# A four-layer kernel on eight cores: the scan of layer 1 on split operands, with its turned directions sent through DRAM

## The chip, the cores and the metric

One Trainium2 chip, all eight cores, in two dies of four. Two cores share an image: each computes it whole (its 1024 positions, handed to the odd core in reverse order) and stores the first 512 positions of the result; the last layer is worked out for these alone. No core talks to another. The metric is the device time in microseconds (us) of the slowest core. The engines are TensorE (PE, with its weight loads as PEld), VectorE (DVE), ScalarE (ACT), GpSimd (POOL) and SyncE (SP, which only issues DMAs); each runs its own list of instructions in order, and they wait for one another on semaphores.

## What is computed

x is (4, 96, 32, 32). Four layers follow each other: layer 0 is a product of pooled channels, layer 1 a selective scan in four directions with convolutions behind it, layers 2 and 3 are attention without softmax and a quantized feed-forward. The change lies in layer 1, of which this is the part that matters (E = 192 channels, N = 16 states, L = 1024 positions):

```
xf = xi.reshape(Bs, E, L)
xt = jnp.swapaxes(xi, 2, 3).reshape(Bs, E, L)
xs = jnp.stack([xf, xf[..., ::-1], xt, xt[..., ::-1]], axis=1)
dbc = jnp.einsum('bkcl,krc->bkrl', xs, x_proj_w)
dlt, b, c = (dbc[:, :, :R], dbc[:, :, R:R + N], dbc[:, :, R + N:])
...
phi = jnp.exp(-jnp.cumsum(dA, axis=3))
h = phi * jnp.cumsum(dbx / (phi + 1e-12), axis=3)
y = jnp.einsum('bkdln,bknl->bkdl', h, c) + Ds[None, :, :, None]
...
ys = (y1 + y2 + y3 + y4).reshape(Bs, E, Hs, Ws)
```

y1 and y2 are the natural directions (forward, backward), y3 and y4 the turned ones, which read the image column by column and whose result has to be put back in natural order. The sum goes through a layer norm over E, is multiplied with the gate z, and enters two convolutions (c1, c2).

## The kernel before, in words

With the given inputs dA is so small that phi is 1 to the last bit; a flag computed on the chip says so, and the kernel then runs `flat_scan` (otherwise `full_scan`, which doesn't run here). With phi = 1 the scan is a masked product: in each of NCH = 8 chunks of 128 positions y = (mask * (B'C))'V + C'H, where V = dlt * x (tile VT), B and C are 16 rows for each direction, and H is the state that enters the chunk (tile HS). B'C is called the gram.

Order of layer 1:

- `layer1_in`: input projection, 3x3 convolution (TensorE for one half of the channels; ScalarE, GpSimd and VectorE for the other), then the projection to B and dt (`pa`) and to C (`pb`). ScalarE and VectorE put them into T_b and T_c: 128 partitions, 32 for each of the four directions (natural forward, natural backward, turned forward, turned backward), 16 of them B or C. In `before`, T_c is two tiles, each zero outside its own 64 partitions (GpSimd's two memsets, L1823), and T_b is copied twice by ScalarE with a mask of its forward or backward partitions into T_bp (L1069). So a gram can contract over all 128 partitions.
- The turn loop, 16 turns (8 natural chunks, 8 turned ones): TensorE transposes (L676) and projects dt (L681); ScalarE copies (L1073) and takes the exponential (L1078); VectorE copies (L1448, odd turns) and multiplies dlt with x (`vt_product`, L1418). Between them VectorE writes the two halves of T_c (L1455 in turn 2, L1457 in turn 6). TensorE may be two turns ahead of the copies.
- The states, 7 steps for both ends at once (L713, L1087, L1472), with the gate matmuls (L693) between them.
- `flat_scan`: chunk by chunk, TensorE makes both directions' grams with f32 operands (L728: two matmuls, 256 columns, natural and turned side by side), VectorE masks them (L1482), TensorE makes the turned result as channels by positions (L752, L753) and the natural one as positions by channels (L759 to L761). ScalarE copies the turned result into natural order (L1107, L1108), and at the end TensorE turns and adds it to the natural rows in PSUM (L767, L768). VectorE works off small setup steps (`prepare`) between the maskings.
- Layer norm by rows (L1503 to L1527 on VectorE, L1138 to L1146 on ScalarE), six idle matmuls, transposes back (`from_rows`, L811 and L812), three idle matmuls, then c1 (L819, L820). Idle matmuls (`keep_warm`, L516) do no work; each is 512 columns of zeros.

An f32 matmul is two instructions with a weight load each; one with F32R operands (L550) or a transpose (L811) is a single one. SyncE's list before: the loads of layer 0 and the weights, with nothing between the last load and the store at the end.

The two lines that set the gram of one chunk and who may make it:

```
for b in range(2):
    o = c % 2 * HL + b * 2 * CH
    last = mm(pc[:, o:o + 2 * CH], chunk(T_bp[b], c), T_cc[:, :, c * CH:(c + 1) * CH], start=True, stop=True)
last.then_inc(ev["w_g"], 1)
```

## Time and profile before

| | us |
|---|---|
| median of 3 runs (range) | 270.16 (269.79 to 270.46) |
| profiled execution | 270.39 |
| its span, slowest core (core 6) | 268.6 |
| spans of the eight cores | 267.3 to 268.6 |
| PE busy in the span | 247.4 (92%) |
| DVE, ACT, POOL busy | 175.0 (65%), 84.9 (32%), 47.6 (18%) |
| chain that ended last, by engine | PE 79%, DVE 10%, ACT 3%, DMA 2% |

The stretches of layer 1 on core 6: turn loop 115.7 to 133.3, states 133.3 to 147.3, `flat_scan` 147.3 to 179.5, rows and c1 from there to 196.5. To read it: a busy engine matters only where it is in the chain that ended last; time that another engine idles beside it costs nothing. DMA engines are nearly idle after 82 us.

### The profile page before, as it was taken

The page shows a single profiled execution, that of the slowest core. Times are in us where ns is not written, and L with a number is a line of the kernel's source. Part 1 is how long each engine was busy: PE and PEld are TensorE (multiplying, and loading weights), DVE is VectorE, ACT ScalarE, POOL GpSimd, SP SyncE. Part 2 cuts the span into 40 slices and gives each one's busy share as a digit, 9 for nine tenths or more (in the row PEclk, how much of TensorE's full clock was granted, in tenths as well). Part 3 has the DMA queues.
Part 4 walks back from the last instruction along what each step waited for, and adds up shares of the span by engine and source line. Part 5 has one row for each costly group of instructions (what it writes and reads, how often), then busy time and mean ns, then how long its engine had stood idle before and what let it go on. Part 6 is the DMA issues. An engine that isn't in the chain of part 4 may idle for free.

```text
span 268.6 us, 2835 instructions; the slowest of 8 cores (267.3 to 268.6 us)
## 1 busy us (share of the span) xinstructions
PE 247.4 (92%) x994; PEld 133.1 (50%) x1000; DVE 175.0 (65%) x380; ACT 84.9 (32%) x186; POOL 47.6 (18%) x36
## 2 busy tenths in 40 slices
PE   6779999999999999998999999979999999788782
PEld 2344444444433434455645898866444358336530
DVE  4959957676663559759743434156899747778654
ACT  4333000000003059648735111133674522172112
POOL 5045085780000207500000000000028000000000
PEclk9999999999999999999999999999999999979979
DMA  6986999968680000000000000000000000000001
GB/s 162 263 222 196 249 295 335 309 202 252 174 239 4 0 1 0 0 0 2 0 1 0 2 0 2 2 6 2 0 0 4 0 0 0 0 2 0 1 0 29
DMA packets 5187, 19.88 MB, mean 74 GB/s; under 512 B 848, under 2 KB 1200, under 8 KB 4784
## 3 DMA queue, kind: packets, MB, share of 16 engines
q1 hardware_dynamic: 4944, 19.40, 25.2%
q10 hardware_dynamic: 224, 0.25, 0.3%
q8 instruction: 9, 0.15, 0.2%
q14 instruction: 10, 0.08, 0.1%
HBM read 17.88 MB, written 0.98 MB: 70 GB/s over the span
## 4 chain that ended last, share of the span: by engine, by line
PE 79%; DVE 10%; ACT 3%; DMA 2%; issue 2%; SPq 0%; DVEq 0%; ACTq 0%
PE px L570 23%; PE px L618 9%; PE px L681 4%; PE px L752 3%; PE pc L728 3%; PE pb L713 2%; PE pa L841 2%; PE pc L676 2%; DMA stack<-p_low 2%; PE px L753 1%; PE pa L693 1%; PE pa L516 1%; PE pa L550 1%; PE pb L516 1%; PE px L693 1%
## 5 line engine op out<-in xcount | busy, mean ns | idle before, releaser
L570 PE MATMUL px<-ring,wsym 128*96 128x512 f32 x144 | 64.4, 592 | 0.0
L570 PEld LDWEIGHTS px<-ring,wsym 128*96 128x96 f32 x144 | 23.4, 163 | 32.1 <-issue 28.5
L1391 DVE TENSOR_TENSOR ring<-rep,ring 128x1024 f32<-128x1024 f32 x12 | 15.9, 1329 | 8.0 <-DMA ring<-pool_dram 8.0
L1029 ACT ACTIVATE arena<-pack 128x128 f32<-128x128 f32 x6 | 1.9, 388 | 58.0 <-DMA bkv<-b_kv_dram 58.0
L1411 DVE SCALAR_TENSOR_TENSOR pa<-arena,pack,pa 128x480 f32<-128x480 f32 (+2 forms) x21 | 18.5, 882 | 0.7
L1482 DVE TENSOR_TENSOR ring<-pc,pack 128x512 f32<-128x512 f32 x8 | 5.5, 691 | 14.4 <-PE pc L728 14.4
L516 PE MATMUL pc<-idle 128*128 128x512 bf16 x45 | 12.9, 424 | 1.4 <-POOL idle L1800 1.3
L618 PE MATMUL px<-arena,ring 128*128 128x512 f32 x32 | 13.9, 592 | 0.0
L1391 DVE TENSOR_TENSOR ring<-rep,pc 128x1024 f32<-128x1024 f32 x9 | 10.9, 1217 | 4.0 <-PE px L570 3.5
L1809 POOL TENSOR_TENSOR arena<-arena 128x480 f32<-128x480 f32 (+2 forms) x6 | 8.0, 1341 | 29.3 <-DMA arena<-pairs_dram 17.8
L681 PE MATMUL px<-pack,arena 128*128 128x384 f32 x32 | 13.1, 490 | 0.0
L1838 POOL MEMSET arena<- 128x204 f32 x2 | 0.6, 320 | 66.2 <-PE pb L768 66.1
L1391 DVE TENSOR_TENSOR ring<-rep,pb 128x1024 f32<-128x1024 f32 x8 | 9.5, 1210 | 3.6 <-PE pb L550 2.0
L1845 POOL TENSOR_TENSOR arena<-arena 128x1024 f32<-128x1024 f32 x3 | 7.1, 2365 | 19.9 <-ACT arena L1184 19.7
L618 PE MATMUL px<-arena 128*128 128x512 f32 x24 | 10.6, 596 | 0.0
L752 PE MATMUL px<-ring,arena 128*128 128x128 f32 (+1 forms) x64 | 10.2, 281 | 0.0
L1418 DVE TENSOR_TENSOR arena<-arena 128x384 f32<-128x384 f32 x16 | 8.6, 555 | 2.1 <-ACT arena L1078 1.9
L1814 POOL TENSOR_TENSOR wsym<-wsym,arena 128x480 f32<-128x480 f32 (+2 forms) x5 | 9.7, 1949 | 0.7
L618 PEld LDWEIGHTS px<-arena,ring 128*128 128x128 f32 x32 | 6.1, 189 | 7.7 <-issue 7.7
L1107 ACT ACTIVATE arena<-px 128x256 f32<-128x256 f32 x4 | 2.4, 612 | 23.0 <-PE px L753 23.0
L1472 DVE COPY arena<-pb 16x192 f32<-16x192 f32 x14 | 5.0, 359 | 6.9 <-PE pb L713 6.9
L1391 DVE TENSOR_TENSOR ring<-rep,pa 128x1024 f32<-128x1024 f32 x6 | 7.2, 1219 | 3.3 <-PE px L570 3.3
(312 smaller groups left out, 485.2 us busy)
## 6 DMA issues: line engine op xcount, KB each, us to landing
ring<-pool_dram SPq DMA_DIRECT2D x12, 512.0 KB, 6.9
pack<-pack_dram SPq DMA_DIRECT2D x6, 527.5 KB, 7.0
arena<-pairs_dram SPq DMA_DIRECT2D x3, 960.0 KB, 11.0
arena<-pairs_dram SPq DMA_DIRECT2D x2, 1152.0 KB, 13.2
arena<-pairs_dram SPq DMA_DIRECT2D x1, 1344.0 KB, 16.0
pool_dram<-pooled SPq DMA_DIRECT2D x6, 128.0 KB, 2.7
arena<-pairs_dram SPq DMA_DIRECT2D x1, 576.0 KB, 8.3
stack<-p_high SPq DMA_DIRECT2D x3, 128.0 KB, 3.4
```

The lines of the kernel that those rows point to most:

```text
L516: mm(bank, idle[:, 0:128], idle[:, :], start=True, stop=True)
L570: return mm(px[0:C, h * HL:(h + 1) * HL], wsym[0:n, t * C:(t + 1) * C], slot(t, n)[:, h * HL:(h + 1) * HL], start=(t == 0), stop=(t == NPA ...
L618: last = mm(img(px[:, :])[:, 16 * h:16 * h + 16, :], diag[:, n * 128:(n + 1) * 128], pad[:, dy + 16 * h:dy + 16 * h + 16, dx:dx + HW], sta ...
L681: mm(q, chunk(T_b, i % NCH), W["w_dt"][:, 2 * E * turn:2 * E * (turn + 1)], start=True, stop=True) \
L728: last = mm(pc[:, o:o + 2 * CH], chunk(T_bp[b], c), T_cc[:, :, c * CH:(c + 1) * CH], start=True, stop=True)
L752: mm(dst, VT[:, NCH + c, b, e], g[:, b, 1, :], start=(b == 0), stop=False)
L1391: v.tensor_tensor(slot(n), row(rep, block), second, mul).then_inc(ev["pair_pp"], 1)
L1411: own(v.scalar_tensor_tensor(out, src, weight(t), out, mul, add))
L1418: v.tensor_tensor(VT[:, i, :, :], DLT[:, i % 4, :, :], both, mul).then_inc(ev["d_v"], 1)
L1809: g.tensor_tensor(part[2], part[2], part[3], ALU.mult).then_inc(ev["pair_wt"], 1)
L1814: g.tensor_tensor(w_pair, w_pair, part[2], ALU.add).then_inc(ev["wsym_late"], 1)
L1845: g.tensor_tensor(c2_acc[2], c2_acc[2], c2_prod[t % 2], ALU.add).then_inc(ev["tap_add"], 1)
```

## The change

- T_c is one tile of 128 partitions, without memsets. T_b and T_c are each split in a high part (ScalarE's copy to F32R, in turns 3 and 9) and the rest (GpSimd's subtraction), which go to DRAM (`split_dram`) in four DMAs of 512 KB and come back in 16 DMAs of 32 rows as stacks: for each direction 64 partitions with (high, low) of B twice and high C, low C beside them, so that one matmul of F32R operands over 64 partitions gives the whole gram.
- `flat_scan` makes the eight turned chunks first and then the eight natural ones, both as positions by channels. The gram is made for one chunk and one of the two orders at a time; the state term contracts over the 64 partitions of T_c and HS that belong to it.
- ScalarE copies the turned rows out pair by pair; SyncE stores them in DRAM (`turn_dram`, eight DMAs) and loads them in natural order (two DMAs); an identity matmul of 192 columns for each chunk adds them.
- The six idle matmuls ahead of `from_rows` go, the three ahead of c1 become six. Semaphore helpers are merged (`own_a`, `own_c`), and TensorE waits for the 16 fills (`bc_in`) ahead of the branch.

```diff
+            def split_out(i, ready, count):
+
+                sp.wait_ge(ev[ready], count)
+                to = split_dram[i:256:2, :] if i < 2 else split_dram[128 * i:128 * (i + 1), :]
+                sp.dma_start(to, (B_split + C_split)[i]).then_inc(ev["out_rows"], 16)
+
+            def stacks_in(first):
+
+                sp.wait_ge(ev["out_rows"], 32 * (first + 1))
+                for t in range(2):
+                    for b in range(2):
+                        for half in range(2):
+                            at, d = 64 * t + 32 * half, 2 * t + b
+                            row_, steps = (128 * (2 + half) + Q * d, [[L, N], [0, 2]]) if first else (2 * Q * d, [[L, 2 * N]])
+                            source = bass.AP(tensor=split_dram.tensor, offset=row_ * L, ap=[*steps, [1, L]])
+                            sp.dma_start((B_stack, C_stack)[first][b][at:at + 32, :].bitcast(F32), source).then_inc(ev["bc_in"], 16)
+
+            def turned_rows():
+
+                for c, n in ((0, 6), (6, 2)):
+                    sp.wait_ge(ev["w_o"], (c + n) // 2)
+                    for a in range(4):
+                        to = turn_dram.rearrange("h (c a) e -> h a c e", a=4)[:, a, c:c + n, :]
+                        sp.dma_start(to, y_wh[Q * a:Q * (a + 1), c:c + n, :]).then_inc(ev["out_rows"], 16)
+                sp.wait_ge(ev["out_rows"], 16 * (4 + 8))
+                by_row = turn_dram.rearrange("(c a) w e -> (a w) c e", c=NCH)
+                for h in range(2):
+                    sp.dma_start(y_hw[:, 4 * h:4 * h + 4, :], by_row[:, 4 * h:4 * h + 4, :]).then_inc(ev["y_in"], 16)
...
             def flat_scan():
-                def gram(c):
...
+                def gram(j):
+
+                    if j >= 2:
+
+                        pe.wait_ge(ev["w_gm"], j - 1)
+                    t, c = 1 - j // NCH, j % NCH
+                    g = slice(64 * t, 64 * t + 64)
                     for b in range(2):
-                        o = c % 2 * HL + b * 2 * CH
-                        last = mm(pc[:, o:o + 2 * CH], chunk(T_bp[b], c), T_cc[:, :, c * CH:(c + 1) * CH], start=True, stop=True)
+                        o = j % 2 * HL + b * CH
+                        last = mm(pc[:, o:o + CH], chunk(B_stack[b], c)[g, :], chunk(C_stack[b], c)[g, :], start=True, stop=True)
                     last.then_inc(ev["w_g"], 1)
+                def chunk_rows(j, y):
+
+                    if j + 1 < TURNS:
+                        gram(j + 1)
+                    pe.wait_ge(ev["w_gm"], j + 1)
+                    t, c = 1 - j // NCH, j % NCH
+                    g = slice(64 * t, 64 * t + 64)
+                    mm(y, GM[:, j % 8, 0, :], VT[:, t * NCH + c, 0, :], start=(c % 2 == 0), stop=False, skip_group_check=True)
+                    mm(y, chunk(T_c, c)[g, :], HS[g, c, :], start=False, stop=False, skip_group_check=True)
+                    mm(y, GM[:, j % 8, 1, :], VT[:, t * NCH + c, 1, :], start=False, stop=t == 1, skip_group_check=True).then_inc(ev["w_r"], 1)
...
+                    chunk_rows(NCH + c, y_row(c))
+                    if c == 6:
+                        pe.wait_ge(ev["y_in"], 32)
+                        add_turned(0)
+                        add_turned(1)
+                for c in range(2, NCH):
+                    add_turned(c)
...
-                keep_warm(3, pa[:, HL:L])
+                keep_warm(6, pa[:, HL:L])
...
+                pe.wait_ge(ev["bc_in"], 256)
                 flat = pe.value_load(flag_i[0:1, 0:1], min_val=0, max_val=1)
...
-                keep_warm(6, px[:, HL:L])
...
-                    if i in (4, 9):
+                    if i in (3, 9):
...
-                        fn(T_bp[b], T_b, ACT.Copy, scale=KC["k_mark"][:, 2 + b:3 + b]).then_inc(ev["tb_nat"], 1)
+                        if i == 9:
+                            act.wait_ge(ev["tc_sb"], 2)
+                        fn((B_split, C_split)[i // 8][0].bitcast(F32R), (T_b, T_c)[i // 8], ACT.Copy).then_inc(ev["bc_hi"], 1)
...
+            for i, (whole, (high, low)) in enumerate(((T_b, B_split), (T_c, C_split))):
+                pool.wait_ge(ev["bc_hi"], i + 1)
+                g.tensor_tensor(low.bitcast(F32R), whole, high, ALU.subtract).then_inc(ev["bc_lo"], 1)
```

How the instructions stand, three places. TensorE in the flat scan, before: the first gram pair, chunk 0 and the second chunk's start (`pc` is the gram, `px` the turned result, `pa` the natural rows, `ring` holds T_bp, T_c and the masked gram, `arena` V and the states).

```order
L728 MATMUL pc<-ring 128x256 x4
L752 MATMUL px<-ring,arena 128x128 x2
L753 MATMUL px<-ring,arena 128x128
L752 MATMUL px<-ring,arena 64x128 x2
L753 MATMUL px<-ring,arena 64x128
L759 MATMUL pa<-arena,ring 128x192
L760 MATMUL pa<-arena,ring 128x192
L761 MATMUL pa<-arena,ring 128x192
```

The same place now, two turned units.

```order
L770 MATMUL pc<-C_stacks,B_stacks 128x128 x4
L780 MATMUL px<-arena,ring 128x192
L781 MATMUL px<-arena,ring 128x192
L782 MATMUL px<-arena,ring 128x192
L770 MATMUL pc<-C_stacks,B_stacks 128x128 x2
L780 MATMUL px<-arena,ring 128x192
```

Nine matmuls for a chunk have become eight in two units: six matmuls of 128 columns for the turned result are three of 192, and the gram has half the columns each time.

The end of TensorE's flat scan now (units 14 and 15 with the added chunks):

```order
L770 MATMUL pc<-C_stacks,B_stacks 128x128 x2
L780 MATMUL pb<-arena,ring 128x192
L781 MATMUL pb<-arena,ring 128x192
L782 MATMUL pb<-arena,ring 128x192
L786 MATMUL pa<-arena,pack 128x192 x2
L780 MATMUL pb<-arena,ring 128x192
L781 MATMUL pb<-arena,ring 128x192
L782 MATMUL pb<-arena,ring 128x192
L786 MATMUL pa<-arena,pack 128x192 x2
L786 MATMUL pb<-arena,pack 128x192 x4
```

The wait for the two loads stands ahead of the first L786; one unit is behind it. Before, the 16 matmuls L767 and L768 were the last of the scan and waited for a copy only.

SyncE now, from the last load of the weights (L479) to the store of the result (L439):

```order
L479 DMA bkv<-b_kv_dram 128x192 x2
L485 DMA split_dram<-arena 128x1024 x2
L496 DMA B_stacks<-split_dram 32x1024 x8
L485 DMA split_dram<-arena 128x1024
L485 DMA split_dram<-ring 128x1024
L496 DMA C_stacks<-split_dram 32x1x1024 x8
L504 DMA turn_dram<-arena 32x6x192 x4
L504 DMA turn_dram<-arena 32x2x192 x4
L508 DMA arena<-turn_dram 128x4x192 x2
L439 DMA out_dram<-xb 96x512
```

Thirty DMAs stand where there were none; C's two parts are behind all of B's.

## Rows read from the trace of the kernel before

**Rows 1.** Chain of waits, layer 1 (start us, us, engine, tile, line, count)
```profile
147.36 1.92 PE pc L728 x8
...
155.61 0.86 PE pc L728 x4
...
157.94 0.52 PE pa L759 x2
159.11 0.86 PE pc L728 x4
...
175.76 0.45 PE pa L767 x2
177.76 0.64 DVE stats L1503 x2
180.30 0.92 ACT arena L1146 x2
181.41 1.24 PE px L516 x5
```

**Rows 2.** Groups of instructions: busy us, mean ns, idle before and its releaser
```profile
L1830 POOL TENSOR_TENSOR arena<-arena 128x1024 f32<-128x1024 f32 x2 | 4.7, 2360 | 8.5 <-ACT arena L1047 8.3
...
L1482 DVE TENSOR_TENSOR ring<-pc,pack 128x512 f32<-128x512 f32 x8 | 5.5, 691 | 14.4 <-PE pc L728 14.4
```

**Rows 3.** Timeline of TensorE (start us, us, ..., what ended idle time before)
```profile
154.37 0.59 PE L759 MATMUL pa<-arena,ring 128*128 128x192 f32 x2
...
155.45 1.03 PE L728 MATMUL pc<-ring 128*128 128x256 f32 x4
...
182.49 0.27 PE L811 MATMUL pc<-pack,arena 128*128 128x128 f32 x1
182.60 0.27 PE L812 MATMUL px<-pack,arena 128*64 128x128 f32 x1
```

**Rows 4.** Timeline of SyncE, three issues in a row
```profile
26.96 1.84 SPq L457 DMA_DIRECT2D rep<-pool_dram  x3
```

**Rows 5.** DMA view: size of one, median us from issue to landing
```profile
GB/s 162 263 222 196 249 295 335 309 202 252 174 239 4 0 1 0 0 0 2 0 1 0 2 0 2 2 6 2 0 0 4 0 0 0 0 2 0 1 0 29
...
ring<-pool_dram SPq DMA_DIRECT2D x12, 512.0 KB, 6.9
...
pool_dram<-pooled SPq DMA_DIRECT2D x6, 128.0 KB, 2.7
...
stack<-p_low SPq DMA_DIRECT2D x3, 128.0 KB, 4.6
...
x<-x_dram SPq DMA_DIRECT2D x1, 192.0 KB, 3.1
...
out_dram<-xb SPq DMA_DIRECT2D x1, 192.0 KB, 2.1
```

**Rows 6.** Timeline of layer 0, VectorE and GpSimd side by side
```profile
47.48 1.41 POOL L1809 TENSOR_TENSOR arena<-arena 128x576 f32<-128x576 f32 x1 [3.49 <-DMA arena<-pairs_dram]
47.52 1.22 DVE L1391 TENSOR_TENSOR ring<-rep,pc 128x1024 f32<-128x1024 f32 x1 [0.81 <-PE px L570]
...
48.85 1.40 POOL L1811 TENSOR_TENSOR wsym<-arena 128x576 f32<-128x576 f32 x1
...
49.32 2.02 DVE L1391 TENSOR_TENSOR ring<-rep,ring 128x1024 f32<-128x1024 f32 x1 [0.57 <-DMA ring<-pool_dram]
```

**Rows 7.** Timeline of the turn loop
```profile
120.67 1.14 ACT L1069 ACTIVATE ring<-arena,pack 128x1024 f32<-128x1024 f32 x1
120.93 1.01 DVE L1418 TENSOR_TENSOR arena<-arena 128x384 f32<-128x384 f32 x2
...
123.72 1.99 DVE L1457 TENSOR_SCALAR ring<-pb,pack 64x1024 f32<-64x1024 f32 x1
...
126.22 0.55 PE L676 MATMUL pc<-pack,arena 128*128 128x128 f32 x3 [0.75 <-DVE arena L1448]
```

**Rows 8.** Core 0: stretch 179.5 to 181 (busy us, PEclk, DMA), then its timeline
```profile
179.50:181.00 1.50, 1.23 (x3) 0.45 (x3) 1.27 (x8) 0.10 (x1) 0.00 (x0) 0.50 0.04 11
...
179.77 2.34 PE L516 MATMUL px<-idle 128*128 128x512 bf16 x5 [2.31 <-ACT arena L1146]
```

More of the change, by code:

```diff
@@ L506, in _ @@
                 setup_part(i)
+            for first in range(2):
+                split_out(2 * first, "bc_hi", first + 1)
+                split_out(2 * first + 1, "bc_lo", first + 1)
+                stacks_in(first)
+            turned_rows()
             store()
@@ L1821, in _ @@
             pool.wait_ge(ev["g_sum"], 2)
-            for t in T_c:
-                g.memset(t, 0.0).then_inc(ev["x_wh"], 1)
             for t in range(1, POOL_TAPS_1):
```

130 lines of the change are left out of this document (57 added, 73 removed).

## The prediction, made before the change was run

> **What bounds the kernel now.** I read the cores first, then the chain of waits, then the timeline of layer 1 engine by engine. The profiled run took 270.39 us with a span of 268.6 us (1.8 us lie around the span); the median of the three runs is 270.16 us, 0.2 less. Steps are summed against 270.39 and the 0.2 is taken off at the end. A difference under 0.3%, some 0.8 us, can't be told from none.
>
> From 147.36 to 175.76 us the chain is TensorE alone, in the flat scan, and it repeats every 3.50 us [rows 1]: a gram of 0.86 (four f32 instructions of 256 columns), turned rows as columns, and natural rows of 1.17. VectorE masks such a gram in 0.69 us and then waits for TensorE [rows 2]. So time that leaves TensorE's list here leaves the kernel, until something else is last. Behind the scan the chain goes through VectorE's statistics and ScalarE's two row scalings, which end at 181.2, and then through idle matmuls (L516) [rows 1] that stand ahead of the transposes for which ScalarE waits; these start at 182.49 [rows 3].
>
> **The part that is shortened.** The new scan has 16 units (8 turned chunks, then 8 natural ones). A unit is a gram of two instructions, one pass, 128 columns, and three f32 matmuls of 192 columns. Those three take 1.08 us, from the start of L759 to the next gram's at 155.45 [rows 3]; that the state term contracts over 64 rows instead of 128 changes no column count, so I give it nothing. A gram of 128 columns in one pass isn't in the trace. Nearest are the transposes L811 and L812, one instruction of 128 columns with a weight load each: they follow each other after 0.11 us [rows 3]. That makes 0.22. The upper bound is the f32 price, half of the present gram, 0.43; the lower a quarter of that, 0.11. I take 0.22: a unit is 1.30 us (1.19 to 1.51).
> The first wait shrinks too: now rows start 1.92 us after the first gram [rows 1]; two short grams and one masking of half the size (0.4) make 1.0. With the end of the gates at 147.35 the turned units end at 147.35 + 1.0 + 8 x 1.30 = 158.75. Masking (0.4) and two small setup steps (0.4) a unit hide under 1.30.
>
> **The trip through DRAM.** ScalarE copies pairs of turned chunks out (384 columns, 0.5 by its 1.14 for 1024 [rows 7], and 0.25 until it starts). SyncE needs 0.61 us for each issue [rows 4]. Four stores start after the third pair and end about when the fourth pair is copied, 0.75 after the last turned unit; the last four start 0.75, 1.4, 2.0 and 2.6 after it. A store of 128 KB lands in 2.7 and one of 192 KB in 2.1 [rows 5]; with 2.4 all are there at 5.0. Then two loads of 393 KB, in runs of 768 bytes. A load of 192 KB took 3.1; the other 590 KB at some 240 GB/s (the page's slices have 162 to 335 [rows 5]) add 2.4, so 5.5. With 0.15 for waking up the rows are in place 10.65 us after the last turned unit (9 to 15; the upper end takes the 4.6 and 6.9 of transfers in a full queue [rows 5]). TensorE has seven natural units as cover, 9.1 us. It stalls 1.55.
> The Trainium skill, "DMA: Bandwidth & Descriptors", section "Anatomy of one DMA", fits about 2.0 us and the bytes at 436 GB/s for DMAs that GpSimd issues. By that the two loads would take 3.8 us, an estimate, and the stall would vanish; no row shows such loads alone, and my sum keeps 5.5.
> After that: 0.1 for waking up, two added chunks 0.72 (identity matmuls of 192 columns, a third of 1.08 each), the last unit 1.08, two more chunks 0.72. The fourth chunk is complete at 158.75 + 10.65 + 2.6 = 172.0; now it is 177.56, when the statistics of 177.76 are released [rows 1]. **Gain 5.55.**
>
> **The idle matmuls.** From the fourth chunk to the transposes it is 4.93 us now; without the six idle ones 3.8 (0.2, then 3.45 from 177.76 to the end of the scalings, then 0.1). **Gain 1.15.** Six instead of three before the first c1 matmul end about when VectorE is ready: **0.1 lost**.
>
> **The preparation, which is added.** B and C are split in high and low parts. ScalarE's two masking copies (1.14 each) become the two high copies, the first of them a step earlier. GpSimd gets two subtractions of 128x1024 with both operands in SBUF, 2.36 us each like L1830 [rows 2]. They fall into the turn loop, where VectorE's products L1418 read two SBUF operands. What then happens is in layer 0 [rows 6]: a VectorE product with both operands in SBUF takes 2.02 at 49.32 and ends 1.1 after the GpSimd operation that was running ended (50.25); alone one takes 1.2. At 47.52, with one operand in PSUM, it takes 1.22 although GpSimd is busy (L1809 from 47.48). So the one waits for the whole other.
> First subtraction: ScalarE's copy, now at 120.67, ends at about 120.85, and GpSimd has the operands from 120.95 to 123.3. VectorE's product of 120.93 starts at 123.3; L1457 starts at 125.9 instead of 123.72; the copy behind it, for which TensorE waits until 126.22 already now [rows 7], comes 2.1 later. Second: the C copy ends at 129.05, the subtraction holds VectorE from 129.35 to 131.7, and two of its copies later TensorE is 1.0 further behind. VectorE catches up with neither, having 0.4 us to spare in two turns. **3.1 lost**; bounds 0 (it catches up, or the operations miss each other) and 4.7 (both in full).
> The Trainium skill ("SBUF — State Buffer", section "Who interferes with whom") calls this an exclusive lock for the whole instruction, between a VectorE operation with two SBUF inputs and a GpSimd operation that reads SBUF. Were it a share of bandwidth instead, the sum would be some 1.5 us better; the row at 49.32 speaks for the lock.
> The stores and 16 fills are on SyncE, which has nothing else: B's low part leaves at 123.4 and lands at 127.7 (2.7, and 384 KB at 240 GB/s), eight issues last until 132.5, C's two parts (ready at 131.7) leave then and land at 138.3, eight issues last until 143.1, the last lands at 145.6 to 147.1. TensorE asks for them after the gates, at 147.35 + 3.1. Cost nothing, with 3 us of slack; without the lock's delay the slack is 0.2 to 1.7. The two GpSimd memsets of T_c (L1823) were off the path: nothing.
>
> **The clock.** The granted clock is 1.00 here on seven cores. But core 0, after 2.31 us of waiting, ran its idle matmuls at 0.50, that is at 1.2 instead of 2.4 GHz [rows 8]. The change lets TensorE wait twice, 1.55 at the trip and 2.5 before the transposes. On core 0 half speed lasted 2.7 us, which costs at most 1.35. I take **1.0 lost**; bounds 0 (seven cores of eight) and 2.7 (twice).
>
> **Sum:** -5.55 - 1.15 + 0.1 + 3.1 + 1.0 = -2.5, so 267.9 profiled, **267.7 us** by the median.
>
> **The rivals.**
> 1. *VectorE absorbs the subtractions.* The turn loop has buffers of four and a little slack. Against it: L1457's 1.99 us already make TensorE wait at 126.22. It gives back 3.1: 264.6 us.
> 2. *The gram is no cheaper than f32 at 128 columns,* 0.43. Nothing shows F32R under 512 columns. The eight turned units cost 1.7 more; in the natural ones the cover grows to 10.6 and the stall goes: 269.4 us.
> 3. *The trip decides, the other sign.* Stores and loads land like those in layer 0's full queue (4.6, 6.9): 15 instead of 10.65 after the last turned unit, and the stall is 5.9: 272.0 us. Slower begins at a landing 2.5 + 0.8 later than forecast, at 13.95. For it: all eight cores make the trip at once, in runs of 768 bytes. Against it: nothing else is in the queues then.
> 4. *The change doesn't get to do what it says:* the stacks come late and TensorE waits with the scan not begun. SyncE's 20 issues at 0.61 are 12 us and each group waits for stores; 2.5 us over the slack and the kernel is where it was: 270.2 us.
>
> **How the numbers follow.** Forecast 0.45 (0.40 of it faster, 0.05 the same), rival 1 0.20 (faster), rival 2 0.15 (0.07 faster, 0.06 the same, 0.02 slower), rival 3 0.12 (slower), rival 4 0.08 (0.01, 0.04, 0.03). Faster 0.68, the same 0.15, slower 0.17. The range goes from just under rival 1, 263.9, to 270.4, past rivals 2 and 4; left out are rival 3 and the far ends of the others.
>
> **What would show it.** Two GpSimd subtractions of about 2.4 us in the turn loop with a VectorE product stretched to some 2.5 to 2.9 at each, and the gates 3 us later than 147.35. Units every 1.30 us. A wait for the loads of 1 to 2 us before the first added chunk. Transposes 3.8 us after the fourth chunk is complete. The forecast is wrong if TensorE waits at the fills, if units take 1.5, or if the wait at the trip is over 4.

## The result and the profile after

The changed kernel takes 295.65 us (median of 4 runs, 294.60 to 296.24) against 270.22 (269.79 to 270.46) beside it on the same chip: the ratio is 1.0928, with a 95% interval of 1.0890 to 1.0966. It is 25 us slower; 267.7 was forecast, with a range of 263.9 to 270.4.

The view by core (span, mean granted clock) of the profiled run says that this is two results in one:

```profile
core 0: 272.2 us, clock 0.978
core 1: 270.2 us, clock 0.991
core 2: 271.5 us, clock 0.985
core 3: 294.4 us, clock 0.892
core 4: 271.3 us, clock 0.984
core 5: 293.2 us, clock 0.886
core 6: 269.6 us, clock 0.991
core 7: 272.4 us, clock 0.977
```

Six cores are some 3 us slower than before (270 to 272 against 267.3 to 268.6), and two are slower by another 22. In the other three runs it was two, three and three cores, each time another set: 10 of 32, counting every core of every run once. Since the slowest core sets the time, every run pays. I call a core fallen when it is one of these, and undisturbed otherwise. Without a fall the kernel would still be slower: the slowest undisturbed core has 272.4 us, and with the 1.8 us around the span that is some 274.

**An undisturbed core.** The timeline of TensorE on core 6 (start, us, engine, line, operands, form, count, idle time before it), from the first gram on:

```profile
147.99 0.66 PE L770 MATMUL pc<-C_stacks,B_stacks 64*128 64x128 f32 x4
148.94 0.59 PE L780 MATMUL px<-arena,ring 128*128 128x192 f32 x2 [0.29 <-DVE ring L1522]
149.46 0.59 PE L781 MATMUL px<-arena,ring 64*128 64x192 f32 x2
149.98 0.59 PE L782 MATMUL px<-arena,ring 128*128 128x192 f32 x2
150.50 0.43 PE L770 MATMUL pc<-C_stacks,B_stacks 64*128 64x128 f32 x2
150.87 0.59 PE L780 MATMUL px<-arena,ring 128*128 128x192 f32 x2
```

The first wait is as forecast (rows 0.95 us after the gram). But a unit takes 150.87 - 148.94 = 1.93 us and not 1.30, and TensorE isn't shown as waiting: the idle brackets are empty. The starts tell where it goes. An f32 matmul of 192 columns used to be followed after 0.36 on average (a third of the 1.08 in [rows 3]); here it is followed after 0.52 each time the form changes from 128 rows (`128*128`) to 64 (`64*128`) or back, and a unit has four such changes (L770, L780, L781, L782, L770). The other side of it is in the rows of the weight loads (busy us, mean ns of one, idle before them), here for the grams and for the turned chunks' state terms on core 6, and in the third line for the grams on core 1 of the kernel with all rows, which comes below:

```profile
L770 PEld LDWEIGHTS pc<-C_stacks,B_stacks 64*128 64x128 f32 x32 | 4.6, 185 | 3.3 <-issue 3.3
L781 PEld LDWEIGHTS px<-arena,ring 64*128 64x128 f32 x16 | 2.4, 184 | 1.8 <-issue 1.8
L770 PEld LDWEIGHTS pc<-C_stacks,B_stacks 128*128 128x128 f32 x32 | 5.5, 190 | 0.2 <-issue 0.2
```

The loads themselves are no longer (185 ns and 190). But the weight loader idles ahead of them, 0.11 us at each state term, and the profile names nobody that it waits for ("issue"). Summed over the weight loads of all units it is 11.5 us, and 0.2 in the kernel with full rows. That is the whole loss: sixteen units that are 0.73 longer than the 1.20 of that kernel make 11.7.

The rest of the layer on core 6: the turn loop with its two subtractions (GpSimd, VectorE, and TensorE, which waits for the copy behind the stretched product), the trip (SyncE), and the end of the scan (TensorE).

```profile
119.30 2.35 POOL L1875 TENSOR_TENSOR arena<-arena 128x1024 fp32r<-128x1024 f32 x1 [7.32 <-ACT arena L1111]
119.40 3.13 DVE L1459 TENSOR_TENSOR arena<-arena 128x384 f32<-128x384 f32 x2
122.92 0.55 PE L716 MATMUL pc<-pack,arena 128*128 128x128 f32 x3 [1.22 <-DVE arena L1489]
...
127.58 2.85 DVE L1459 TENSOR_TENSOR arena<-arena 128x384 f32<-128x384 f32 x2
...
160.77 6.62 SPq L504 DMA_DIRECT2D turn_dram<-arena  x8
170.49 0.95 SPq L508 DMA_DIRECT2D arena<-turn_dram  x2
...
177.43 0.81 PE L786 MATMUL pa<-arena,pack 128*128 128x192 f32 x4
...
180.09 1.46 PE L786 MATMUL pb<-arena,pack 128*128 128x192 f32 x8
183.50 0.30 PE L854 MATMUL pc<-pack,arena 128*128 128x128 f32 x1 [1.94 <-ACT arena L1188]
```

One product of the pair at 119.40 takes some 2.6 us (the pair has 3.13, and [rows 7] has 1.01), one of the pair at 127.58 some 2.3. At 177.43 the added chunks start without any wait for the loads: with units this long, the trip is covered. The transposes start at 183.50, 3.4 after the fourth chunk is complete (180.09, when the next one begins).

**A fallen core.** The same stretch on core 3:

```profile
150.51 0.59 PE L780 MATMUL px<-arena,ring 128*128 128x192 f32 x2 [0.29 <-DVE ring L1522]
...
152.56 1.01 PE L780 MATMUL px<-arena,ring 128*128 128x192 f32 x2
153.49 1.01 PE L781 MATMUL px<-arena,ring 64*128 64x192 f32 x2
...
155.98 1.01 PE L780 MATMUL px<-arena,ring 128*128 128x192 f32 x2
```

and its stretches (length, PE busy with instructions, granted clock, DMA share, GB/s):

```profile
140.00:148.00 8.00, 8.00 (x59) 1.00 0.30 68
...
150.00:152.00 2.00, 1.71 (x8) 1.00 0.00 0
152.00:154.00 2.00, 2.00 (x7) 0.56 0.00 0
...
160.00:180.00 20.00, 20.00 (x49) 0.50 0.17 41
...
210.00:215.00 5.00, 5.00 (x28) 1.00 0.02 3
```

Some 2.6 us after the first gram (149.56) the granted clock falls from 1.00 to 0.50 (from 2.4 to 1.2 GHz) and stays there to the scan's end. The last wait of TensorE before it is the 0.29 us that ends at 150.51; from there on the profile has it busy all the time. A unit takes 155.98 - 152.56 = 3.42 us instead of 1.93; over fifteen units that adds 22 us, which is the difference between the cores. Before, the same stretch had 1.00 on every core.

### The profile page after: what moved, and what is told of

It reads as the page before. It is cut to its first block, busy times and chain, and to the rows that moved or that the text cites. A ratio compares the mean times of both kernels' runs of the same rounds, so it can differ in the third digit from the quotient of the medians.

```text
span 294.4 us, 2748 instructions; the slowest of 8 cores (269.6 to 294.4 us)
## 1 busy us (share of the span) xinstructions
PE 272.0 (92%) x933; PEld 139.8 (47%) x933; DVE 179.0 (61%) x388; ACT 82.7 (28%) x182; POOL 50.0 (17%) x36
## 4 chain that ended last, share of the span: by engine, by line
PE 72%; DVE 18%; ACT 3%; issue 2%; DVEq 0%; ACTq 0%
PE px L610 22%; DVE pa L1452 4%; PE px L658 4%; PE pc L770 3%; PE px L780 2%; PE px L721 2%; PE px L782 2%; PE px L781 2%; PE pb L753 2%; DVE pb L1452 2%; PE pa L556 2%; PE pc L716 1%; PE pb L782 1%; PE pa L782 1%; PE pa L780 1%
## 5 line engine op out<-in xcount | busy, mean ns | idle before, releaser
L610 PE MATMUL px<-ring,wsym 128*96 128x512 f32 x144 | 65.3, 598 | 0.0
L1522 DVE TENSOR_TENSOR ring<-pc,pack 128x256 f32<-128x256 f32 x16 | 6.7, 424 | 38.0 <-PE pc L770 32.8
L1432 DVE TENSOR_TENSOR ring<-rep,ring 128x1024 f32<-128x1024 f32 x12 | 16.7, 1393 | 6.3 <-DMA ring<-pool_dram 6.3
L1459 DVE TENSOR_TENSOR arena<-arena 128x384 f32<-128x384 f32 x16 | 12.4, 796 | 1.0 <-ACT arena L1120 1.0
L1867 POOL TENSOR_TENSOR arena<-arena 128x1024 f32<-128x1024 f32 x2 | 4.7, 2366 | 43.0 <-ACT arena L1088 42.9
L716 PE MATMUL pc<-pack,arena 128*128 128x128 f32 x48 | 8.1, 276 | 2.8 <-DVE arena L1489 2.8
L716 PEld LDWEIGHTS pc<-pack,arena 128*128 128x128 f32 x48 | 5.9, 140 | 9.2 <-DVE arena L1489 5.2
L770 PEld LDWEIGHTS pc<-C_stacks,B_stacks 64*128 64x128 f32 x32 | 7.4, 289 | 6.1 <-issue 6.1
L1886 POOL TENSOR_TENSOR arena<-arena 128x1024 f32<-128x1024 f32 x3 | 7.1, 2360 | 18.1 <-ACT arena L1226 17.8
L770 PE MATMUL pc<-C_stacks,B_stacks 64*128 64x128 f32 x32 | 10.1, 418 | 0.0
```

What stands on the lines that cost most here:

```text
L610: return mm(px[0:C, h * HL:(h + 1) * HL], wsym[0:n, t * C:(t + 1) * C], slot(t, n)[:, h * HL:(h + 1) * HL], start=(t == 0), stop=(t == NPA ...
L716: last = pe.transpose(p[:, o:o + 128], x, KC["k_id"][:, :])
L770: last = mm(pc[:, o:o + CH], chunk(B_stack[b], c)[g, :], chunk(C_stack[b], c)[g, :], start=True, stop=True)
L1432: v.tensor_tensor(slot(n), row(rep, block), second, mul).then_inc(ev["pair_pp"], 1)
L1459: v.tensor_tensor(VT[:, i, :, :], DLT[:, i % 4, :, :], both, mul).then_inc(ev["d_v"], 1)
```

## The experiments

Three theories for the unit: the change between 64 and 128 rows costs (1), the change between one-pass and four-pass matmuls costs (2), 64 rows are slow by themselves (3). For the clock, several, told as they come. Each kernel ran beside the kernel before. "Fallen" counts single cores, eight in each run.

**The state term first.** From the changed kernel:

```
-mm(y, GM[:, j % 8, 0, :], VT[...0, :], start=(c % 2 == 0), ...)
-mm(y, chunk(T_c, c)[g, :], HS[g, c, :], start=False, ...)
+mm(y, chunk(T_c, c)[g, :], HS[g, c, :], start=(c % 2 == 0), ...)
+mm(y, GM[:, j % 8, 0, :], VT[...0, :], start=False, ...)
```

> The changed kernel with one reorder: in each of the sixteen units of the flat scan the state term over 64 rows comes ahead of the two products over 128 rows instead of between them, so that the grams and the state term, all three over 64 rows, stand together: two changes between 64 and 128 rows a unit instead of four. The result is the same. On an undisturbed core of the changed kernel a unit takes 1.93 us where I forecast 1.30. Theory 1 (each change between 64 and 128 rows lays a weight load bare, (1.93 - 1.30) / 4 = 0.16 us each): unit 1.61, 5 us less on an undisturbed core (269.6 becomes about 264.5). Theory 2 (the change between the one-pass grams and the four-pass matmuls costs it, 0.32 each): unit 1.93, no gain. Theory 3 (a matmul over 64 rows is slow by itself, whatever stands beside it): unit 1.93, no gain. On the clock: if the thin stream of theory 1 is what brings TensorE down to 0.50 on some cores, fewer cores or none are at 0.50 in the scan, and the slowest core comes near 265 instead of 295.6; if the wait ahead of the first gram brings it down, two to four cores stay at 0.50 and the slowest core stands at 285 to 292.

**All 128 rows.** The grams and the state term lose their `[g, :]` (and add up both directions, which is another result).

> The changed kernel with every matmul of the flat scan over all 128 rows. The grams and the state terms then add up both directions, which is another result; columns, passes, waits and DMAs stay. Theory 1 (changes between 64 and 128 rows): unit 1.30 instead of 1.93, 10.1 us less of scan; the trip through DRAM then shows, since the second eight units cover less of it: about 1 us given back, an undisturbed core at 260 to 261.5. Theory 2 (one-pass beside four-pass): 1.93, 269.6 stays. Theory 3 (64 rows slow by themselves): 1.30 too. Clock: theory 1's thin stream gone, all eight cores at 1.00 through the scan and the kernel's time 260 to 263; if it is the wait ahead of the first gram or the one-pass grams that bring the clock down, two to four cores at 0.50 and 275 to 285.

**The state term alone over 64 rows.** Only the grams lose it.

> The changed kernel with the grams over all 128 rows (they then add up both directions, another result) and the state term still over 64 rows, between the two products: two changes between 64 and 128 rows a unit, both at the state term. Theory 1: unit 1.61, as with the state term moved to the front, an undisturbed core near 264.5. Theory 2 (one-pass beside four-pass): unit 1.93. Theory 3 (64 rows slow by themselves, the two grams and the state term alike): two of three are gone, unit 1.51. Clock: between the changed kernel and the one with all rows, by theory 1 fewer cores at 0.50 than in the changed kernel.

**The kernel before with the state term over 64 rows.**

```
-mm(dst, HS[:, c, e], chunk(T_c[1], c), ...)
+mm(dst, HS[64:128, c, e], chunk(T_c[1], c)[64:128, :], ...)
-mm(y, chunk(T_c[0], c), HS[:, c, :], ...)
+mm(y, chunk(T_c[0], c)[0:64, :], HS[0:64, c, :], ...)
```

> The kernel before with one edit: its three state terms of each chunk (two turned, one not) contract over the 64 rows that are not zero instead of over all 128. The result is the same, the columns too. No gram is one-pass there, and nothing else of the change is in it. Theory 1: six changes between 64 and 128 rows a chunk, 48 in all at 0.16 us = 7.6 us, an undisturbed core at 276 to 278 where before has 267 to 269. My prediction's step that the 64 rows cost nothing: 270.2. Theory 2 (one-pass beside four-pass): 270.2. Theory 3: 24 matmuls over 64 rows at some 0.2 us = 5 us. Clock: if a stream thinned by these changes brings the clock down, some cores are at 0.50 in the flat scan here too, and the slowest core stands above 290; if it takes the one-pass grams or the later start, all cores keep 1.00.

Measured, with the unit from one start of a line's matmuls to the next:

| | changes a unit | unit, us | spans, undisturbed | fallen | time, us | ratio to before |
|---|---|---|---|---|---|---|
| changed kernel | 4 | 1.93 | 269.4 to 272.4 | 10 of 32 | 295.65 | 1.093 |
| state term first | 2 | 1.59 | 264.2 to 268.0 | 3 of 32 | 277.77 (269.54 to 288.38) | 0.998 (0.996 to 1.000) without the fallen |
| all 128 rows | 0 | 1.20 | 259.2 to 267.4 | 0 of 32 | 268.51 | 0.993 (0.991 to 0.995) |
| state term alone over 64 | 2 | 1.59 | 264.7 to 269.0 | 0 of 32 | 269.75 | 0.998 (0.996 to 1.001) |
| before, state term over 64 | 6 a chunk | | 271.7 to 274.5 | 0 of 32 | 276.09 | 1.021 (1.019 to 1.023) |

Theory 1 has all of them. The timeline with two changes (the state term first), then that with none:

```profile
153.57 0.54 PE L780 MATMUL px<-arena,ring 64*128 64x192 f32 x2
154.04 0.59 PE L781 MATMUL px<-arena,ring 128*128 128x192 f32 x2
154.47 0.49 PE L782 MATMUL px<-arena,ring 128*128 128x192 f32 x2
154.88 0.43 PE L770 MATMUL pc<-C_stacks,B_stacks 64*128 64x128 f32 x2
155.16 0.54 PE L780 MATMUL px<-arena,ring 64*128 64x192 f32 x2
```

```profile
150.78 0.47 PE L770 MATMUL pc<-C_stacks,B_stacks 128*128 128x128 f32 x2
151.08 0.54 PE L780 MATMUL px<-arena,ring 128*128 128x192 f32 x2
151.46 0.49 PE L781 MATMUL px<-arena,ring 128*128 128x192 f32 x2
151.78 0.49 PE L782 MATMUL px<-arena,ring 128*128 128x192 f32 x2
151.98 0.47 PE L770 MATMUL pc<-C_stacks,B_stacks 128*128 128x128 f32 x2
152.28 0.54 PE L780 MATMUL px<-arena,ring 128*128 128x192 f32 x2
```

Theory 3 wanted 1.93 for the reorder, which changes no matmul, only its neighbours; theory 2 wanted 1.93 for all three forms of the changed kernel, and 270.2 for the kernel before. A change costs (1.93 - 1.20) / 4 = 0.18 us, and 0.20 in the two kernels with two. In the kernel before, 48 of them cost 276.09 - 270.19 = 5.9 us, 0.12 each (I had 0.16, so 7.6). That kernel is the failed step of my prediction by itself: the same result, the same columns, half the rows, 2% slower.

The kernel with all rows missed its own forecast of 260 to 263, and the next two experiments come from that. Two of its cores at the wait for the loads (core 1 with a span of 259.2, then core 6 with 266.0, on which the four matmuls behind the longer wait take 1.65 us instead of 0.92):

```profile
167.21 0.92 PE L786 MATMUL pa<-arena,pack 128*128 128x192 f32 x4 [0.56 <-DMA arena<-turn_dram]
```

```profile
171.89 1.65 PE L786 MATMUL pa<-arena,pack 128*128 128x192 f32 x4 [4.50 <-DMA arena<-turn_dram]
```

The last turned unit ends eight units of 1.20 after the first rows (148.63 and 149.38), at 158.2 on the one and 159.0 on the other. So the trip takes 9.0 us on one core and 12.9 on another, in one run; the other six lie between. Where units are short it is the bound; in the changed kernel it hid behind the slow units.

**Without the trip.**

```
-mm(y_row(c), KC["k_id"][:, :], y_hw[:, c, :], ...)
+mm(y_row(c), KC["k_id"][:, :], y_wh[:, c, :], ...)
-pe.wait_ge(ev["y_in"], 32)
+pe.wait_ge(ev["w_o"], 4)
```

> The kernel with every matmul of the flat scan over all 128 rows, and TensorE adds the turned rows from where ScalarE left them instead of waiting for the trip through DRAM (they are then added unturned, and the grams and state terms still add up both directions: another result). The DMAs of the trip stay, nobody waits for them. With the trip, one core waited 0.56 us for it and had a span of 259.2, another waited 4.50 us, then had a granted clock of 0.66 for ten us, and a span of 266.0; the slowest core decides. Theory (with the changes between 64 and 128 rows gone, the trip is what is left): no core waits, all eight spans at 258 to 260.5, the kernel's time 260.5 to 262.5 instead of 268.5. Rival (the spread of the cores comes from elsewhere, such as the gates' end or layer 0): some cores stay at 264 to 266 and the time at 266 or more.

**Zeros for the low parts.** GpSimd's `tensor_tensor(low, whole, high, subtract)` becomes `memset(low, 0.0)`.

> The kernel without the wait for the trip, and GpSimd fills the low parts of B and C with zeros instead of subtracting (the low parts are left out of the result). From the first transpose of the turn loop to the first gram the kernel before takes 31.6 us on every core, the changed one 33.9: 2.3 more. Theory (GpSimd's two subtractions and VectorE's products hold each other up): most of it goes, 31.6 to 32.3 from the first transpose to the first gram, and 1.6 to 2.3 us less than the kernel without the wait for the trip. Rival (ScalarE's two copies of 1.05 us, later in its queue than the two masked copies before, or other work in the loop make it): the 33.9 stay.

Without the trip: 265.50 us (ratio 0.981, 0.977 to 0.986), 3.0 less than with it, and spans of 258.3 to 264.4. No core waits for loads. The forecast of 260.5 to 262.5 missed: cores at 264 remain, and on core 2 of the profiled run the granted clock was 0.50 in the idle matmuls behind the wait for the transposes (five took 2.34 us), a wait that had grown to 3.90 us. So part of what the trip costs is given back at the next wait. VectorE's side of it, on that core:

```profile
171.11 1.16 DVE L1542 BATCH_NORM_STATS2 stats<-pa 128x6 f32<-128x192 f32 x4 [4.32 <-PE pb L786]
```

These statistics need the first four chunks, which are complete when the next one begins at 169.47. They start 1.6 us later, and from the fourth chunk to the transposes it takes 5.4 us instead of the changed kernel's 3.4. What holds VectorE there no run shows.

With zeros: 263.10 us, 2.4 less than without the trip. From the first transpose of the turn loop to the first gram it takes 31.6 us on all eight cores before, 33.9 in the changed kernel, with all rows and without the trip, and 31.5 on all eight with memsets (from the first weight load of L676 or L716). VectorE's pairs of products take 1.01 and 1.22 there instead of 3.13 and 2.85. The subtractions' hold on VectorE costs 2.3 to 2.4 us, and ScalarE's two copies, which stayed, cost no more than the two masked copies before.

**Idle matmuls in the unit, and at the start.** Both from the changed kernel; the first adds to each unit, behind L782, two of `mm(pc[:, o:o + 2 * CH], idle[:, 0:128], idle[:, 0:2 * CH], start=True, stop=True)`, the second a `keep_warm(6)` behind `gram(0)`.

> The changed kernel with work added: two idle matmuls of 256 columns (bf16, over 128 rows, into a part of the grams' bank that nobody reads) at the end of each of the sixteen units. The result is the same, the four changes between 64 and 128 rows a unit stay. An undisturbed core gets slower by 16 x 0.21 = 3.4 us: 273 to 275. Theory (what keeps TensorE at 0.50 through the scan is that its stream of small and half-height matmuls asks for too little of it): the added work keeps the granted clock at 1.00 on all cores, and the kernel's time falls from 295.6 to 275 to 277, less with more work. Rival (the clock falls for another reason: the wait at the scan's start, or chance on a core): two to four cores stay at 0.50, and the time rises to 300 or more.

> The changed kernel with six idle matmuls of 512 columns (1.3 us at full clock) behind the first gram, where TensorE otherwise waits 0.95 us for VectorE's mask. The result is the same. If the stream of the units itself brings the clock down, two to four cores are at 0.50 in the scan as in the changed kernel, and the time stays at 294 to 297. If it is the wait at the scan's start that tips it, all cores keep 1.00, and the time is 271 to 273.

Both are half right. With idle matmuls in the unit (2.15 us now) 2 of 32 cores had fallen, and the runs are 279.5, 279.6, 304.0 and 305.2. With them at the start 2 of 32, both in one run: 274.9, 275.5, 275.8 and 313.4. In that run the two have 311.6 and 311.5 us, 40 more than an undisturbed core where every other fall costs at most 26, and no trace of that run was kept: it isn't shown to be the same event; in the other three runs none of 24 cores fell. So falls were rarer with either, and neither is shown to remove them. As undisturbed cores go, both are slower than the changed kernel, as they should be; those with idle matmuls in the unit had 274.0 to 280.0 where 273 to 275 was expected.

**The grams alone over 64 rows**, the counterpart of the state term alone.

> The changed kernel with the state term over all 128 rows (it then adds up both directions, another result) and the grams over 64 rows: two changes a unit, both at the grams. The counterpart of the kernel with the state term alone over 64 rows, which had a unit of 1.59 us and no core at 0.50 in 32 looks. Theory 1: unit 1.59 here too, undisturbed cores at 265 to 267.5. Clock, theory A (what brings TensorE to 0.50 on some cores is the one-pass grams over 64 rows, present in all four kernels that showed it): one to four of 32 cores at 0.50 and a run or two at 285 or more. Theory B (it is the share of bare time in the unit, 0.2 here as in both kernels with two changes): 0 to 3 of 32; a count of 0 speaks against A.

A unit of 1.53 us, spans of 263.3 to 266.7, 267.93 us (ratio 0.991, 0.988 to 0.993), and none of 32 cores fallen. That speaks against theory A of this experiment, the half-height grams as the culprit.

**Four changes with full grams; bare time with full rows; a dense stretch in the middle.** The first cuts the state term in two:

```
+mm(y[:, 0:96], chunk(T_c, c)[g, :], HS[g, c, 0:96], start=(c % 2 == 0), ...)
 mm(y, GM[:, j % 8, 0, :], VT[...0, :], start=False, ...)
+mm(y[:, 96:E], chunk(T_c, c)[g, :], HS[g, c, 96:E], ...)
 mm(y, GM[:, j % 8, 1, :], VT[...1, :], ...)
```

> The changed kernel with grams over 128 rows (they add up both directions, another result) and the state term over 64 rows cut in two halves of 96 columns, one ahead of the first product and one between the two: four changes between 64 and 128 rows a unit, the same work otherwise. With the state term in one piece there were two changes, a unit of 1.59 us and no core at 0.50 in 32 looks. Theory 1: four changes give 1.9 us again, an undisturbed core at 269 to 271. Theory A (bare time brings the clock down): cores at 0.50 in some runs, as often as in the changed kernel (10 of 32 looks) or a little less. Theory C (it takes the grams over 64 rows): none of 48, and 271 to 273.

The second has, in the padded kernel below, `gram(j)` in its own unit instead of `gram(j + 1)`:

> The padded kernel (every matmul of the flat scan over 128 rows, correct result) with one reorder: each unit's grams are issued in the unit itself instead of one unit ahead, so that TensorE waits for VectorE's mask in every unit (the first wait, 0.95 us from the gram to the rows, then stands in all sixteen). The unit grows from 1.21 to about 2.0 us, a little more than the changed kernel's 1.93, without a single change of rows: an undisturbed core at 264 + 15 x 0.8 = 276. Theory A (a stream with that much bare time brings TensorE to 0.50, whatever makes the gaps): some cores are at 0.50 through the scan, runs at 295 or more. Theory B (it takes the half-height matmuls): none of 48 looks at 0.50, 276 to 279.

The third is the changed kernel with `keep_warm(20, pa[:, HL:L])` between the two loops over chunks:

> The changed kernel with twenty idle matmuls (4.3 us at full clock, 8.6 at half) between the eight turned units and the eight others. The result is the same. Undisturbed cores: part of the time covers the trip, 4.3 us more, 273 to 276. Theory (a core that fell stays at 0.50 because the stream stays thin; a dense stretch gives the clock back): cores that fell are at 1.00 again in the second eight units, and lose about 10 us less there: slowest core at 285 to 290 instead of 294. Rival (the fall lasts for a fixed time or to the end of the scan whatever runs): 300 or more. Rival (the dense stretch comes and the clock falls a second time in the second half): 295 to 300.

Four changes with full grams: 298.64 us (ratio 1.103, 1.100 to 1.105), a unit of 1.99, and 13 of 64 cores fallen. The undisturbed ones have 272.6 to 278.9, where 269 to 271 was expected; core 2 of the profiled run (278.9) loses 1.53 us between two transposes and has 0.76 granted from 190 to 200. Core 1 of its profiled run:

```profile
148.00:152.00 4.00, 3.71 (x18) 0.88 0.00 0
152.00:156.00 4.00, 4.00 (x13) 0.50 0.00 0
```

Bare time with full rows: 277.45 us, a unit of 2.00, and none of 32 cores has fallen:

```profile
153.28 0.59 PE L783 MATMUL px<-arena,ring 128*128 128x192 f32 x2 [0.52 <-DVE ring L1523]
...
155.28 0.59 PE L783 MATMUL px<-arena,ring 128*128 128x192 f32 x2 [0.59 <-DVE ring L1523]
```

These two are the pair that tells: the same length of unit, in one with waits and full rows, in the other with changes of rows and no wait of TensorE, and only the second falls. Both ran on one and the same chip. Bare time, whatever makes it, isn't enough (theory A of these two experiments), and half-height grams aren't needed (theory C).

The dense stretch: 289.91 us (ratio 1.069, 1.066 to 1.071); the undisturbed cores rose to 273.7 to 277.2, and 24 of 64 cores had fallen, at 285.9 to 289.9. Core 4, fallen, around the twenty idle matmuls (175.1 to 180.9):

```profile
172.00:176.00 4.00, 4.00 (x11) 0.50 0.15 38
176.00:180.00 4.00, 4.00 (x16) 0.76 0.22 50
180.00:184.00 4.00, 4.00 (x18) 1.00 0.23 42
```

It comes back to 1.00 in the middle of them and keeps it through the second eight units, which are the same units as those in which it was at 0.50. Work that computes nothing makes the kernel 5.7 us faster. So a fall isn't the state that these units must end in: it has to be entered, in all traces kept at the start of the scan, and once in it the units didn't lead out.

**Full rows, each direction by itself.** The zeros come back: the B stacks of the two directions and the two halves of T_c have tiles of their own, over memory that layer 0 no longer needs.

```
+B_turned, T_turned = tiles [128, 2 * L] F32R, [128, L] F32
+B_stack = [[s[:, b * L:(b + 1) * L] for b in range(2)] for s in (B_stacks, B_turned)]
-... chunk(B_stack[b], c)[g, :], chunk(C_stack[b], c)[g, :] ...
+... chunk(B_stack[t][b], c), chunk(C_stack[b], c) ...
-mm(y, chunk(T_c, c)[g, :], HS[g, c, :], ...)
+mm(y, chunk(T_cs[t], c), HS[:, c, :], ...)
+for t in (B_stacks[64:128, :], B_turned[0:64, :], T_turned[0:64, :]): g.memset(t, 0.0)
+g.tensor_copy(T_turned[64:128, :], T_c[64:128, :]); g.memset(T_c[64:128, :], 0.0)
```

> A correct form of the kernel with 128 rows everywhere: the B stacks and B/C's state operands of each direction in tiles of their own whose other 64 rows are zero, so that grams and state terms contract over all 128 rows with the changed kernel's result. GpSimd fills the zeros (three memsets ahead of the convolution, a copy and a memset of 64 rows behind the second subtraction). The wait for the trip through DRAM stands behind the last unit instead of behind the fifteenth. Theory (changes between 64 and 128 rows were the loss): unit 1.21 as in the kernel with all rows (which had 268.5 us), no core at 0.50 through the scan, up to 1.2 us less wait for the trip, and up to 2 us more in the turn loop if GpSimd's copy holds VectorE up as the subtractions do: 267 to 270, best guess 268.3. Rival (it was the sum of both directions that made that kernel fast, not the rows): 290 or more.

> The same with eight idle matmuls (1.7 us) ahead of the wait for the trip, and three instead of six ahead of the first convolution matmuls of layer 1. In the kernel with all rows one core waited 4.50 us for the trip and then had 0.66 granted for ten us. Theory: the idle matmuls shorten the bare wait on the late cores and keep the clock, and three idle matmuls fewer give 0.6 us: 265.5 to 268, and 0.5 to 2 us under the padded kernel without them. Rival: where the trip is early, the idle matmuls come on top (1.7 us), and the clock falls anyway: equal or 1 us slower than the padded kernel.

> The padded kernel with three instead of six idle matmuls ahead of the first convolution matmuls of layer 1, which in it started right behind the idle ones without a wait. The result is the same. Three times 0.21 us are to be had if VectorE's rows are there by then: 267.2 against 267.8. Rival (in the kernel before those matmuls waited 0.53 us for VectorE behind three idle ones, so they do here): 267.7, no gain.

> The kernel before with the change's two edits of idle matmuls alone: the six ahead of the rows' transposes removed, six instead of three ahead of the first convolution matmuls. The result is the same. My prediction's steps: 1.15 us gained by the six, 0.1 lost by the three more: 269.1 against 270.2. Rival (the three more stand on the path in full, 0.6 us): 269.7. Rival (the transposes wait for ScalarE's rows anyway): no gain, 270.2 to 270.8.

| | time, us (runs) | ratio to before |
|---|---|---|
| padded | 267.82 (266.91 to 268.65) | 0.992 (0.989 to 0.994) |
| padded, eight idle ahead of the loads, three behind | 267.43 (266.63 to 269.29) | 0.991 (0.987 to 0.994) |
| padded, three idle behind | 268.99 (268.12 to 269.89) | 0.994 (0.992 to 0.996) |
| before, its idle matmuls as in the change | 269.40 (268.74 to 270.24) | 0.996 (0.995 to 0.998) |

The padded kernel beats both, by 0.8% and by 9.4%: unit 1.20, and none of 128 cores fallen in its three forms. The zeros cost TensorE nothing, but making them isn't free: the copy behind the second subtraction holds the next product up as the subtraction did (core 2):

```profile
128.45 3.70 DVE L1460 TENSOR_TENSOR arena<-arena 128x384 f32<-128x384 f32 x2
130.48 1.25 POOL L1881 COPY T_turned<-ring 64x1024 f32<-64x1024 f32 x1
```

The pair takes 3.70 us instead of 2.85, and the stretch from the first transpose to the first gram 34.7 instead of 33.9, on all eight cores. The kernel still waits for the trip (2.56 us on core 2 of its profiled run). The idle matmuls ahead of the loads make no difference that these runs can tell, and three behind instead of six gain nothing: the forecasts of 0.5 to 2 and of 0.6 us both fell. In the kernel before, the edit of idle matmuls alone gives 0.9 us (0.6 to 1.5 by the ratio), where my two steps had 1.05.

## Why the prediction was wrong

1. **The step that failed: "that the state term contracts over 64 rows instead of 128 changes no column count, so I give it nothing",** and with it the unit of 1.30. I priced matmuls by columns, from rows in which every neighbour had the same height. Half-height ones beside full ones cost 0.18 us at each change, 0.73 a unit. With all rows full the same unit takes 1.20, so my 1.30 was 0.10 too high for what it described and 0.63 too low for what was built. The 0.22 for the grams was about right: at the 0.32 from L781 to L782 in the full unit above, three f32 matmuls make 0.96 and leave 0.24. Rival 2 is refuted, since a unit of 1.20 leaves no room for 0.43.

   The Trainium skill, "TensorEngine Tiling (Array Packing)", section "Key Properties", states that changing the tiling mode drains the TensorE, and its section "Available Configurations" lists 64 rows as another mode than 128. I didn't weigh it. By that rule these kernels should lose time at each change of height, and that is what the experiments show, with 0.12 to 0.20 us as its price here. What a change of columns alone costs (`128*128` to `128*64`) no experiment tested: the transposes L811 and L812 follow each other after 0.11 us [rows 3], no later than three transposes of one form, but in the scan before L752 follows L753 after 0.32 (core 6, 153.25 to 153.57), where two instructions of one form take 0.22.

2. **What that does to an undisturbed core.** On core 6 the fifteen units from the first rows to the first added chunks take 177.43 - 148.94 = 28.5 us instead of 15 x 1.30 = 19.5: 9.0 more, and the stall of 1.55 at the trip goes, being covered: 7.4. My 28.6 us from the first gram to the transposes (35.3 before, as a mean over the cores, less 5.55 and 1.15) become 36.0; the six undisturbed cores have 35.5, about as long as before. The whole forecast gain went there.

3. **The clock, 1.0 lost with bounds of 0 and 2.7: 22 lost.** This is most of the 25 us. I looked for it where TensorE waits. It fell where TensorE was busy, 1.2 to 2.6 us behind its last wait in the traces of fallen cores, in a stretch that had 1.00 before. I had no rival for it. No kernel without changes between heights fell (47 of 160 cores in the three kernels with four changes and nothing added at the start or in the unit, against none of 256 in the seven changed kernels with no change of height; on one and the same chip, 37 of 128 against none of 80), and bare time is not sufficient. With idle matmuls in the place of the wait where the scan begins 2 of 32 cores fell instead of 10.

   What stays open: how changes of height bring the clock down, which no run shows; why, of kernels with two changes a unit, the one with the state term first had 3 of 32 falls and the two others none of 64, and why the kernel before with six changes a chunk had none. The counts are too small to tell a rule from chance.

4. **The exclusion between GpSimd and VectorE, 3.1 lost (0 to 4.7): 2.3.** Right in mechanism and place (119.40 and 127.58, products of some 2.6 and 2.3 us where 2.5 to 2.9 was the mark). The size is smaller since behind the second one TensorE waited 0.37 us and not 1.0. Rival 1 is refuted by 31.5 against 33.9.

5. **The fills: right.** The trace shows no idle time before the first gram on core 6; the last issue of a fill ends at 140.2, and the gates end at 147.99. Rival 4 is refuted.

6. **The trip, 10.65 us: on core 6 of the changed kernel** the loads' two issues start at 170.49, 6.5 us after the last turned unit (164.0), and a load lands 4.3 after its issue by the DMA view, the second at about 175.3: 11.3 in all. The size was right within 1, in part by luck: the stores took 6.5 where I had 5.15, the loads 4.8 where I had 5.5. The spread between the cores of the kernel with all rows (9.0 to 12.9) was within my 9 to 15, and my sum took one value where the slowest core takes the worst of eight. Rival 3's landing at 15 came nowhere, and the forecast stall of 1.55 didn't come either, since the units were slow; with units of 1.20 the trip costs 3.0 us.

7. **The idle matmuls, 1.15 gained and 0.1 lost: right** by the kernel before with that edit alone (0.9 us). From the fourth chunk to the transposes it takes 3.4 us, where I had 3.8.

The sum with the measured terms: -2.5, +7.4 for the units, -0.8 for the exclusion, -1.0 for waits that cost no clock on most undisturbed cores is +3.1; the undisturbed cores' mean span is 271.2 against 267.9, +3.3. Then 22 for a fallen core.

## What to carry to other kernels

Price a matmul beside its neighbours, not by its columns: if a contraction shrinks to 64 rows while those around it keep 128, either group the small ones or pad them with zeros, since zeros cost TensorE nothing and the change does; then price the instructions that make the zeros (0.85 us here). When a kernel runs on eight cores, look at all of them in several runs before explaining a time: an event with a chance of a third on a core is nearly certain on the slowest of eight. And a transfer that hides behind a stage is priced against that stage as it will be once it is fast, with the spread between cores.

## What the runs showed of the hardware that I hadn't expected

- A change between matmuls over 64 and over 128 partitions costs 0.12 to 0.20 us at a granted clock of 1.00, in either direction, and the profile shows it neither as idle time of TensorE's matmuls nor as a wait for anybody: the starts tell (0.52 us apart instead of 0.32 to 0.38), and the idle time of the weight loader that is put to "issue" (11.5 us against 0.2).
- TensorE went from 2.4 to 1.2 GHz in a stretch in which the profile has it busy without a gap, and stayed there for 50 us; in the kernel with the dense stretch it came back to 2.4 GHz within twenty idle matmuls of 512 columns, and the same units then ran on at 2.4 GHz.
- Waits of 0.52 to 0.61 us in every unit of 2.00 us, with full rows, left the clock at 1.00 on all cores through the scan.
- Two GpSimd memsets of 128x1024 (0.95 us each) in the place of the subtractions left VectorE's products at 1.01 and 1.22 us a pair.
- A GpSimd copy of 64x1024 (1.25 us) beside VectorE's products of two SBUF operands made a pair of them 0.85 us longer.
